# x scaled in eight pieces instead of five, and the candidate gate's product with x2 made one stage earlier and stored

**Profiler page.** The page is one execution under the profiler, slowest core; times in us unless marked ns, Lnnn a source line. Parts: engine busy times, 40 slices in busy tenths (PEclk is TensorE's granted clock), DMA queues, the critical chain, the costliest instruction groups (busy, mean ns, idle before and its releaser), DMA issues. The chain is left out here.

```text
span 5634.7 us, 104476 instructions
## 1 busy us (share of the span) xinstructions
PE 4777.9 (85%) x27497; PEld 3774.6 (67%) x27497; DVE 3858.3 (68%) x11909; ACT 2724.4 (48%) x6602; POOL 2987.3 (53%) x2962
## 2 busy tenths in 40 slices
PE   4399996666799989999999997888799999447887
PEld 4378885555688867777777775777566666226887
DVE  8467775776688855555555554888677777786676
ACT  2644444655333322222222223776666666794555
POOL 0077765777677743333333325777455554006776
PEclk5599997778899989999999998999899999558999
DMA  3879994555677754444444443877555554794554
GB/s 118 283 228 276 273 273 145 150 148 147 182 240 239 235 167 150 152 149 152 150 152 149 152 141 102 205 198 200 187 170 162 165 170 140 238 306 131 153 149 140
DMA packets 522952, 1023.82 MB, mean 182 GB/s; under 512 B 107859, under 2 KB 115066, under 8 KB 519738
## 3 DMA queue, kind: packets, MB, share of 16 engines
q1 hardware_dynamic: 422970, 803.07, 43.3%
q0 software_dynamic: 99840, 219.14, 16.4%
HBM read 686.55 MB, written 335.29 MB: 181 GB/s over the span
## 5 line engine op out<-in xcount | busy, mean ns | idle before, releaser
L840 POOL DMA_INDIRECT s_rows<-t_h,s_index x416 | 525.2, 1263 | 831.4 <-DVE s_index L833 730.3
L840 POOL DMA_INDIRECT cb_rows<-t_x,cb_index x416 | 396.0, 952 | 456.9 <-DVE cb_index L833 333.5
L840 POOL DMA_INDIRECT g_rows<-t_x,g_index x416 | 415.8, 1000 | 414.8 <-issue 385.1
L840 POOL DMA_INDIRECT at_rows<-t_m,at_index x416 | 423.5, 1018 | 381.9 <-DVE at_index L833 277.3
L840 POOL DMA_INDIRECT s_rows<-t_v,s_index x416 | 400.9, 964 | 211.4 <-issue 123.4
L840 POOL DMA_INDIRECT s_rows<-t_x,s_index x416 | 416.9, 1002 | 152.8 <-issue 117.3
L840 POOL DMA_INDIRECT g_rows<-t_h,g_index x416 | 402.8, 968 | 171.9 <-issue 123.1
L904 PE MATMUL bank<-s_onehot,s_hi 128*128 128x80 f32 (+9 forms) x1758 | 438.1, 289 | 42.4 <-DVE s_lo L875 26.6
L1723 DVE TENSOR_TENSOR s_rout<-bank,s_x 128x512 f32<-128x512 f32 x98 | 67.8, 692 | 586.9 <-PE bank L1667 586.9
L904 PE MATMUL bank<-g_onehot,g_rows 128*128 128x80 f32 (+9 forms) x1172 | 297.7, 418 | 198.5 <-DMA g_rows<-t_h,g_index 178.0
L904 PE MATMUL bank<-s_onehot,s_lo 128*128 128x80 f32 (+9 forms) x1758 | 432.2, 286 | 0.0
(11 more groups left out here) (333 smaller groups left out, 12990.5 us busy)
## 6 DMA issues: line engine op xcount, KB each, us to landing
s_scale<-inv_d SPq DMA_DIRECT2D x196, 256.0 KB
t_h<-s_hout SPq DMA_DIRECT2D x98, 512.0 KB
s_own<-t_h SPq DMA_DIRECT2D x98, 512.0 KB
t_m<-s_mout SPq DMA_DIRECT2D x98, 264.0 KB
at_own<-t_m SPq DMA_DIRECT2D x98, 264.0 KB
t_x<-so_x SPq DMA_DIRECT2D x98, 256.0 KB, 4.3
g_own<-t_x SPq DMA_DIRECT2D x98, 256.0 KB
g_scale<-dinv_d SPq DMA_DIRECT2D x98, 256.0 KB
```

What stands on the lines that cost most here:

```text
L840: pool.indirect_dma_start(out=self.rows[:, self.ring(q) + k, :], out_offset=None, in_=self.table[0:NPAD, :], in_offset=bass.IndirectOffset ...
```

**Timings so far.**

| what | before |
|---|---|
| time, median of 3 runs (lowest to highest) | 5639.57 us (5635.73 to 5640.15) |
| the profiled execution's own time; its span | 5636.52 us; 5634.7 us |
| mean granted TensorE clock | 0.902 |
| busy PE, DVE, ACT, POOL | 4777.9, 3858.3, 2724.4, 2987.3 us |
| scaling of x: first and last on ScalarE | 88.8 to 270.2 us |
| `sage_third`: first to last gather | 3423.6 to 3950.0 us |
| `attend`: first to last gather | 3994.5 to 4755.4 us |
| DMA packets, MB | 522952, 1023.82 |

**Reference program.**

```python
deg = segment_sum(ones, dst) + 1;  dinv = rsqrt(deg)       # used to scale x
# layer 3
messages = (xs @ W_msg + b_msg) * sigmoid(xs @ W_att[:d] + xd @ W_att[d:] + b_att)
gi = segment_sum(messages, dst) @ W_ih.T + b_ih
gh = x @ W_hh.T + b_hh
i_r, i_z, i_n = jnp.split(gi, 3, axis=1)
h_r, h_z, h_n = jnp.split(gh, 3, axis=1)
r = sigmoid(i_r + h_r);  z = sigmoid(i_z + h_z)
n = tanh(i_n + r * h_n)                                    # the candidate gate
h_new = (1.0 - z) * n + z * x
```

**Change tried.** x is scaled in eight pieces with other boundaries; a piece's reciprocal comes three or four rounds after its last round. In `sage_third`, TensorE multiplies the x2 slab by the third part of W_hh into bank 5, ScalarE copies it to SBUF and SyncE stores it as a slab `hxt` (256 KB a group). The transposes now go to bank 4 alone, where banks 4 and 5 alternated, and stand last in TensorE's order. In `attend` the product is gone; VectorE reads the slab, loaded again from HBM, where it read bank 5, and the product of the sums alternates between banks 5 and 6.

```diff
-PIECES = ((0, 6), (6, 22), (22, 42), (42, 64), (64, T))
+PIECES = ((0, 6), (6, 14), (14, 24), (24, 36), (36, 50), (50, 64), (64, 82), (82, T))
...
-ROOT_AT = (None, 5, 13, 26, 55)
+ROOT_AT = (None, 5, 13, 23, 34, 47, 61, 76)
...
+    hxt = dram("hxt", (T, P, GRP))
...
-                        if n == LAST_ROUND[i] + (3 if i == 0 else 5):
+                        if n == LAST_ROUND[i] + (3 if i < 3 else 4):
                             invert_roots(i)
...  sage_third
+            hx, st_h, noted, hidden = ph.pair("hx", [P, GRP]), ph.sems("stored_h"), ph.sem("noted"), ph.sem("hidden")
...
                     (11, lambda q: store(sp, q, slab_of(x2t, q.t), xt[q.u][:, :], held, st_x)),
+                    (13, lambda q: store(sp, q, slab_of(hxt, q.t), hx[q.u][:, :], noted, st_h)),
...
                 def turn(q):
                     pe.wait_ge(ln.applied, q.t + 1)
-                    if not is_first(q.t):
-                        pe.wait_ge(held, q.t - 1)
+                    if not (isinstance(q.t, int) and q.t < 1):
+                        pe.wait_ge(held, q.t)
                     for b in range(BLK):
-                        last = pe.transpose(bank[4 + q.u][:, b * P:(b + 1) * P],
+                        last = pe.transpose(bank[4][:, b * P:(b + 1) * P],
                                             x2[q.u][:, b * D:(b + 1) * D], ident[:, :])
                     last.then_inc(turned, 1)
 
                 def message(q):
                     pe.wait_ge(held, q.t + 1)
+                    if not (isinstance(q.t, int) and q.t < 1):
+                        pe.wait_ge(noted, q.t)
+                    pe.matmul(bank[5][:, :], whh_s[:, 2 * P:3 * P], xt[q.u][:, :], start=True, stop=True)\
+                      .then_inc(hidden, 1)
...
-                over_groups(pe, [(9, turn), (3, flip), (1, sums), (11, message)])
+                over_groups(pe, [(3, flip), (1, sums), (11, message), (9, turn)])
...
-                    act.activation(xt[q.u][:, :], bank[4 + q.u][:, :], ACT.Copy).then_inc(held, 1)
-
-                over_groups(act, [(2, catch), (10, hold), (4, weight), (6, lambda q: ln.root(act, q)), (8, apply)])
+                    act.activation(xt[q.u][:, :], bank[4][:, :], ACT.Copy).then_inc(held, 1)
+
+                def note(q):
+                    act.wait_ge(hidden, q.t + 1)
+                    if not is_first(q.t):
+                        act.wait_ge(st_h[q.u], q.n * 16)
+                    act.activation(hx[q.u][:, :], bank[5][:, :], ACT.Copy).then_inc(noted, 1)
+
+                over_groups(act, [(2, catch), (12, note), (10, hold), (4, weight), (6, lambda q: ln.root(act, q)),
+                                  (8, apply)])
...  attend
+            hx, loaded_h = ph.pair("hx", [P, GRP], n=XS), ph.sems("loaded_h", XS)
...
                     load(sp, q, own_rows[q.u][:, :], own_group(t_m, q.t), loaded_m[q.u], mailed)
+                    load(sp, q, hx[s][:, :], slab_of(hxt, q.t), loaded_h[s], mixed, XS)
...
-                    if not (isinstance(q.t, int) and q.t < 1):
-                        pe.wait_ge(mixed, q.t)
-                    f = slice(2 * P, 3 * P)
-                    pe.matmul(bank[5][:, :], whh_s[:, f], xq[:, :], start=True, stop=True)
-                    pe.matmul(bank[6][:, :], wih_s[:, f], agg[q.u][:, :], start=True, stop=True)\
+                    if not is_first(q.t):
+                        pe.wait_ge(mixed, q.t - 1)
+                    pe.matmul(bank[5 + q.u][:, :], wih_s[:, 2 * P:3 * P], agg[q.u][:, :], start=True, stop=True)\
                       .then_inc(joined, 1)
...
                 def blend(q):
                     dve.wait_ge(opened, q.t + 1)
-                    dve.wait_ge(joined, q.t + 1)
-                    dve.scalar_tensor_tensor(out=mix[q.u][:, :], in0=bank[5][:, :], scalar=bhh_c[:, 2:3],
+                    dve.wait_ge(loaded_h[q.d % XS], q.use(XS) * 16 + 16)
+                    dve.scalar_tensor_tensor(out=mix[q.u][:, :], in0=hx[q.d % XS][:, :], scalar=bhh_c[:, 2:3],
                                              in1=r[q.u][:, :], op0=ALU.add, op1=ALU.mult).then_inc(link, 1)
                     dve.wait_ge(link, q.t + 1)
-                    dve.tensor_tensor(mix[q.u][:, :], mix[q.u][:, :], bank[6][:, :], ALU.add)\
+                    dve.wait_ge(joined, q.t + 1)
+                    dve.tensor_tensor(mix[q.u][:, :], mix[q.u][:, :], bank[5 + q.u][:, :], ALU.add)\
                        .then_inc(mixed, 1)
```

More of the change, by code:

```diff
@@ L1769, in _ @@
                                          asks[q.u][:, :], biased, st_a))])
-                all_stored(sp, st_x, st_m, st_a)
+                all_stored(sp, st_x, st_m, st_a, st_h)
             @block.tensor
```

**After the run.** Run time went down by 1.6%.

| what | before | after |
|---|---|---|
| time, median (lowest to highest) | 5638.23 us (5635.73 to 5640.15, 4 runs) | 5548.58 us (5542.6 to 5556.38, 4 runs) |
| ratio to the kernel before, 95% interval | | 0.9842 [0.983, 0.9854] |
| the profiled execution's own time; its span | 5636.52 us; 5634.7 us | 5548.76 us; 5547.0 us |
| mean granted TensorE clock | 0.902 | 0.932 |
| busy PE, DVE, ACT, POOL | 4777.9, 3858.3, 2724.4, 2987.3 us | 4744.4, 3861.5, 2782.1, 3017.4 us |

The gain is 89.7 us, 1.6%. Each stage starts with its first gather (the stage between `attend` and the last with the first load of x2), so the differences of these starts say where the time went.

A forecast was written before the change was run, and what follows sets the result against it. It took TensorE to limit attend, GpSimd to pace sage_third and ScalarE's waits to lengthen the first stage. Sum: 5639.6 - 80 + 10 - 20 = 5550 us, range 5525 to 5590.

The forecast's parts named there:

- attend, forecast -80 us: Attention stage, limited by TensorE: five products a group instead of six saves 98 x 0.86 = 84 us, of which 80 should show.
- The 4 us that the forecast withheld for VectorE: Attention stage: 80 of 84 us should show, since VectorE would reach only about 84% of the shorter group.
- The reload of the slab, taken as free: Attention stage: loading the slab again adds 256 KB a group at a DMA share of 0.57, counted as no cost.
- The first stage, forecast -20 us: Scaling of x: eight pieces shorten ScalarE's 14.3 us idle before a root and leave fewer groups for the end; -20 us.
- a few us: First stage: VectorE's extra small operations for the eight pieces delay its end by a few us.
- 16 groups at 1.46 us: End of the first stage: only 16 groups are left, 23 us, where the last 34 took 50 us, 1.46 us each.
- sage_third, forecast +10 us as 0.1 us a group: Stage receiving the moved product, paced by GpSimd's gathers: it grows by 0.1 us a group, 10 us in all.
- TensorE's 1.03 us of idle: In sage_third: TensorE idles 76 us over 74 groups, 1.03 us a group, so a 0.86 us product almost fits.
- ScalarE would take another copy: In sage_third: ScalarE takes another 0.6 us copy, one of the reasons for +0.1 us a group.
- the slab's store would load the DMA queues further: In sage_third: the slab's store loads DMA already at 0.78, one of the reasons for +0.1 us a group.
- The way to a slower kernel: sage_third stretches from 5.4 to 6.5 us a group (+108 us), attend stays near 8: about 5710 us; slower, chance 0.04.

**Why the prediction was right, and where a term was not.**

The main cause of the 89.7 us gained: `attend` is limited by what TensorE streams (it is busy all the time), and the change takes one product of 0.86 us out of each of its 98 groups and puts it into `sage_third`, where TensorE had idle time. The proof is the changed kernel with that one product computed in `attend` again, with everything else of the change kept: 5630.6 us against 5548.6, 82 us of the gain gone, and the stage at 827.8 us where it was 829.5 before the change and 745.6 after. The eight pieces give about 20 us more in the first stage, and `sage_third` takes some 10 back.

- **attend, forecast -80 us from 98 x 0.86 = 84 us: right.** Measured -83.9 us by the stage starts. TensorE stays busy all the time at the full clock. The 4 us that the forecast withheld for VectorE were not lost: VectorE came to 84% (419.79 of 500 us), as forecast, and did not limit.
- **The reload of the slab, taken as free: right.** DMA share in `attend` went from 0.57 to 0.71, and the stage lost nothing of the 84 us.
- **The first stage, forecast -20 us: right.** Measured -21.3 us, and with the pieces changed alone the whole kernel gained 20.9 us (14 to 28 by the interval). Two sizes inside it were off by a little. VectorE's last reciprocal came 2.7 us later (222.0 against 219.3 us; "a few us" was forecast). For the end, 16 groups at 1.46 us were forecast, 23 us; it took about 27 us, from 222 to 249.4. The 1.46 us came from a tail in which 11 groups had been loaded ahead while ScalarE waited; with the wait gone, an estimate is that both transfers of a group, 524 KB, must pass at the 321 GB/s measured from 215 to 250 us, which is 1.63 us. From 222 us on ScalarE waits for its loads alone (6.1 us).
- **sage_third, forecast +10 us as 0.1 us a group: the sum right in the profile (+10.7), its step wrong.** The sum gave three reasons: the product would almost fill TensorE's 1.03 us of idle, ScalarE would take another copy, and the slab's store would load the DMA queues further. The first does not show: without the product in that stage the kernel took 5551.0 us, no less, though TensorE's idle doubled from 35 to 73 us in 400. The store does: without it the kernel took 5539.7 us, 8.9 us less by the medians and about 15 by the ratios, though only 4.8 us of the 15.1 in the profiled pair lie in this stage. Nor is it an even cost per group. From first to last gather the stage grew from 526.4 to 530.6 us, and after the last gather from 44.5 to 51.0, when DMA ran at a share of 0.81. That second part took 46.9 us without the store at a share of 0.55, 44.5 and 47.9 us in two kernels with the old stage, and 51.0 to 56.7 us in four kernels with the store. So the store costs 4 to 10 us there, as far as one kernel without it can show; the 3 us or so ahead of the last gather stay without the store (529.9 us) and without the product (529.5), and their cause is open, as the added ScalarE copy was not tried by itself. The size varies by run: three kernels with the product moved gave 581.6, 586.9 and 588.4 us, two with the old stage 570.9 and 575.5, so 12 us on average.
- **Two things the sum left out.** The other stages cost 6.8 us in the profiled pair, nearly all of it ahead of `sage_third`. From the first gather to that stage the six kernels with eight pieces took 3142.9 to 3151.1 us with the same code, so this is within what the same code varies by; but the two with five pieces took 3141.9 and 3142.7 us, so it is not excluded that the earlier start is given back in part. And the single bank for the transposes would have cost some 19 to 28 us had TensorE kept its old order: with the transposes put first again the kernel took 5576.3 us (27.7 us more by the medians, about 19 by the ratios), and TensorE waited 58.7 us in 400 for ScalarE to empty the bank.
- **The way to a slower kernel did not come about**: from first to last gather `sage_third` kept 5.4 us a group where it would have taken 6.5 (526.4 and 530.6 us over the groups), and nothing in `attend` held the group at 8 us. The 5710 us given for that way leave `attend` 18 us of gain (5639.6 + 108 - 20 is 5728), which is 7.9 us a group where it was 8.1.

The forecast sum was 5550 us and the measured time 5548.6. Part of that closeness is luck, as the 4 us too few in `attend` and the 7 us not foreseen elsewhere go against each other, and as the +10 us was reached through a product that costs nothing measurable.

**What to carry to other kernels.**

When a stage's limit is one engine that is never idle, and work in it depends only on data that an earlier stage holds, make it where that engine has room and store the result: here 0.86 us a group moved at a price of about 0.1. Price the store, not only the engine, and look for it in the drain after the last gather as well (51.0 to 56.7 us with the store, 46.9 without). A change that takes away a second buffer must also move its user in the engine's order, behind work that covers the wait (here 22 to 29 us of the stage). When input processing waits for pieces, small last pieces help until the loads set the pace; take the rate for the new tail from the bytes, not from a tail that began with full buffers.

**What the runs showed of the hardware.**

The granted clock of TensorE in the first stage was 0.50 (1.2 GHz) in three profiles (the kernel before, the pieces changed alone, the slab's store left out) and 1.00 (2.4 GHz) in the other five, from 60 us on. In the first 60 us, in which TensorE is busy 6.6 or 6.7 us, it averaged 0.67 in the three and 1.00 in the five: it fell within those 60 us or not at all. The stage took the same time at either level: ScalarE's first scaling began at 88.8 us before and 88.9 us after, and VectorE's last reciprocal began between 221.29 and 221.45 us in all six kernels with eight pieces, two of them at the lower level. The windows from 90 to 215 us, the kernel before and then after:

```profile
90.00:215.00 125.00, 93.48 (x1443) 92.58 (x1441) 99.63 (x140) 77.04 (x257) 0.00 (x0) 0.50 0.71 234
```

```profile
90.00:215.00 125.00, 95.78 (x1454) 94.78 (x1452) 100.07 (x148) 94.54 (x312) 0.00 (x0) 1.00 0.88 291
```

TensorE's busy time is about the same at half the clock, so in this stage the clock is no part of the gain. For the whole kernel the runs do not agree: of the 15 runs of the kernel before, ten at a mean clock of 0.927 to 0.929 took 5638.3 us on average and five at 0.902 to 0.906 took 5644.1, while with the slab's store left out the one run at 0.908 was the fastest of four (5533.8 us). ScalarE's 77 and 95 us show the pieces that came sooner.

DMA busy shares did not grow in proportion to the bytes: in `sage_third` 199 GB/s showed as 0.78 and 246 GB/s as 0.86. A share near 0.8 left room for a quarter more, and yet VectorE's wait for the small store `asks_d` grew from 2.6 to 20.3 us in 400. The highest rate of a stretch here was 340 GB/s at a share of 0.99, from 215 to 250 us with the pieces changed alone. The Trainium skill, "DMA: Bandwidth & Descriptors", section "Where 436 GB/s comes from", puts the HBM limit of one core near 358 GB/s; this stretch of about equal loads and stores stays under it, which does not show that it is what limits here.

VectorE's first gate operation took 751 ns (the median) with one operand in PSUM and 736 ns in the changed kernel, where that operand comes from SBUF. The place is not shown to be the reason: with the product computed in `attend` again and the operand still in SBUF the median was 751 ns. The rows are of the kernel before, the changed one and that one (ns: lowest, median, highest):

```profile
L2028 DVE SCALAR_TENSOR_TENSOR at_mix<-bank,bhh_c,at_r x98: 734/751/752, 4032.3 to 4811.3; 128x512 f32<-128x512 f32 x98
L2042 DVE SCALAR_TENSOR_TENSOR at_mix<-at_hx,bhh_c,at_r x98: 732/736/815, 4029.9 to 4723.6; 128x512 f32<-128x512 f32 x98
L2043 DVE SCALAR_TENSOR_TENSOR at_mix<-at_hx,bhh_c,at_r x98: 731/751/753, 4028.5 to 4806.4; 128x512 f32<-128x512 f32 x98
```

For another operation of the same stage, the addition of two tensors, the Trainium skill, "VectorE: DVE Perf Modes", section "The perf-mode tier table (the rule you actually need)", has fp32 `tensor_tensor` at the same 1x rate from SBUF and from PSUM. The trace agrees: in the kernel before, the 128x512 TENSOR_TENSOR that reads a bank took 687 ns and the one that reads SBUF alone 692 ns, less than 1% apart.
